# Reading the list of tile and chunk couples eight at a time, as 16-bit numbers

### Which function is being tuned?

```python
# first block, h = relu(layernorm(x))
msg = h[src] + edge_attr_64
agg = segment_sum(msg, dst, N) / maximum(deg, 1)[:, None]
...
# each of three layers
out1 = seg_mean((h @ lin1_w[l].T)[src], dst, n)
out2 = seg_mean((h @ lin2_w[l].T)[dst], src, n)
h = relu(h @ root_w[l].T + root_b[l] + out1 + out2)
```

### What was edited?

The places, chunks and wait counts of eight couples now stand side by side in one row of 18 unsigned 16-bit numbers. Each step loads the row with one instruction, then waits for the chunk and the bank of its last couple, once in eight couples and not once in four. Making the list takes ten more small VectorE instructions over both directions. The semaphore that counts finished couples goes up every four couples, as it did.

```diff
-        self.pair = s.sb("pair", [1, 2, 2 * HOTS, 10], I32)
+        self.list = s.sb("list", [1, 2, STEPS, 2 * STEP + 2], U16)
...
-    def add(self, t, d, n, msg, starts=None):
-
-        at = d * HOTS + n
-        for b in (2 * n, 2 * n + 1):
-            if b >= BATCHES:
-                continue
-            why = "worked out from ranks, clamped to the tables"
-            _, places = self.nc.values_load_multi_w_load_instructions(self.k.pair[0:1, d, b, 4:8], engines=[t.engine], min_val=0, max_val=(8 * BANKS - 1) * D, skip_runtime_bounds_check_because=why)
-            _, chunks = self.nc.values_load_multi_w_load_instructions(self.k.pair[0:1, d, b, 0:4] if starts is None else starts[0:1, b, :], engines=[t.engine], min_val=0, max_val=msg.shape[1] - msg.shape[1] // C, skip_runtime_bounds_check_because=why)
-            _, waits = self.nc.values_load_multi_w_load_instructions(self.k.pair[0:1, d, b, 8:10], engines=[t.engine], min_val=1, max_val=2 * max(CG, G))
+    def add(self, t, d, n, msg, list_of):
+
+        hot = d * HOTS + n
+        if n % (STEP // 8) == 0:
+            i = n // (STEP // 8)
+            why = "places, chunks and counts are clamped or bounded where the list is made"
+            _, at = self.nc.values_load_multi_w_load_instructions(list_of[0:1, i, :], engines=[t.engine], min_val=0, max_val=msg.shape[1], skip_runtime_bounds_check_because=why)
+            within = lambda v, low, high: self.nc.s_assert_within(v, low, high, skip_runtime_bounds_check_because=why)
+            self.places = [within(v, 0, (8 * BANKS - 1) * D) for v in at[0:STEP]]
+            self.chunks = [within(v, 0, msg.shape[1] - msg.shape[1] // C) for v in at[STEP:2 * STEP]]
+            waits = [within(v, 1, 2 * max(CG, G)) for v in at[2 * STEP:]]
             t.wait_ge(self.arrived, waits[0])
             t.wait_ge(self.free, waits[1])
-            t.wait_ge(self.hot, at + 1)
-            for q in range(4):
-                if 4 * b + q < PAIRS:
-                    last = self.nc.tensor.matmul(self.ring[:, bass.ds(places[q], D)], self.oh[:, at % 3, 4 * (b % 2) + q, :], msg[:, bass.ds(chunks[q], D)], start=False, stop=True, skip_group_check=True)
-            last.then_inc(self.done, 1)
+        t.wait_ge(self.hot, hot + 1)
+        for q in range(8):
+            if 8 * n + q < PAIRS:
+                place, chunk = self.places[8 * n % STEP + q], self.chunks[8 * n % STEP + q]
+                add = self.nc.tensor.matmul(self.ring[:, bass.ds(place, D)], self.oh[:, hot % 3, q, :], msg[:, bass.ds(chunk, D)], start=False, stop=True, skip_group_check=True)
+                if q % 4 == 3 or 8 * n + q == PAIRS - 1:
+                    add.then_inc(self.done, 1)
```

More of the change, by code:

```diff
@@ L17 @@
 I32 = mybir.dt.int32
+U16 = mybir.dt.uint16
 ALU = mybir.AluOpType
@@ L38 @@
 HOTS = (PAIRS + 7) // 8
+STEP = 8
+STEPS = (PAIRS + STEP - 1) // STEP
+WIDE = STEPS * STEP
 LAG = (C + J - 1) // 8
@@ L156, in __init__ @@
         self.tables = [nc.dram_tensor(f"sorted{d}", (P * C, w), F32, kind="Internal").ap() for d, w in enumerate((W_ROW, 4))]
-        self.iota = s.sb("iota", [P, 8 * HOTS])
-        self.iota16 = s.sb("iota16", [P, 8 * HOTS], F16)
+        self.iota = s.sb("iota", [P, WIDE])
+        self.iota16 = s.sb("iota16", [P, WIDE], F16)
         self.below = s.sb("below", [P, P], F16)
         self.upto = s.sb("upto", [P, P], F16)
-        self.ones = s.sb("ones", [P, 8 * HOTS])
+        self.ones = s.sb("ones", [P, WIDE])
         self.ones16 = s.sb("ones16", [P, P], F16)
@@ L342, in rank_first @@
         less = s.sb("less", [P, 2, C])
-        iota_i = s.sb("iota_i", [P, 8 * HOTS], I32)
+        iota_i = s.sb("iota_i", [P, WIDE], I32)
         iotap_i = s.sb("iotap_i", [P, 1], I32)
@@ L371, in _ @@
             def _(pool):
-                nc.gpsimd.iota(iota_i[:, :], [[1, 8 * HOTS]], base=0, channel_multiplier=0).then_inc(iota_done, 1)
+                nc.gpsimd.iota(iota_i[:, :], [[1, WIDE]], base=0, channel_multiplier=0).then_inc(iota_done, 1)
                 nc.gpsimd.iota(iotap_i[:, :], [[1, 1]], base=0, channel_multiplier=1).then_inc(iota_done, 1)
@@ L414, in sorted_tables @@
 def sorted_tables(nc, k, so, d, rows_of):
-    W = 8 * HOTS
+    W = WIDE
     HALF = W // 2
@@ L438, in sorted_tables @@
         chunk_i = s.sb("chunk_i", [1, W], I32)
+        fours_i = s.sb("fours_i", [1, W], I32)
+        starts_i = s.sb("starts_i", [1, W], I32)
         last_i = s.sb("last_i", [1, G], I32)
@@ L495, in _ @@
                 ch.link(nc.vector.tensor_scalar(ring_i[:, :], ring_i[:, :], 8 * BANKS - 1, 6, ALU.bitwise_and, ALU.logical_shift_left))
[L496 to L503, removed]
+                by_step = lambda x: x.rearrange("p (b q) -> p b q", q=STEP)
+                ch.link(nc.vector.tensor_scalar(tile_i[:, :], tile_i[:, :], 1 + d * G, None, ALU.add))
+                ch.link(nc.vector.tensor_scalar(fours_i[:, :], chunk_i[:, :], 2, None, ALU.logical_shift_right))
+                ch.link(nc.vector.tensor_scalar(fours_i[:, :], fours_i[:, :], 1 + d * CG, None, ALU.add))
+                for to, width in ((k.list[:, d], D), (so.first_list, W_ROW))[0:2 - d]:
+                    ch.link(nc.vector.tensor_scalar(starts_i[:, :], chunk_i[:, :], width, None, ALU.mult))
+                    nc.vector.tensor_copy(to[:, :, 0:STEP], by_step(ring_i[:, :]))
+                    nc.vector.tensor_copy(to[:, :, STEP:2 * STEP], by_step(starts_i[:, :]))
+                    nc.vector.tensor_copy(to[:, :, 2 * STEP], by_step(fours_i[:, :])[:, :, STEP - 1])
+                    ch.link(nc.vector.tensor_copy(to[:, :, 2 * STEP + 1], by_step(tile_i[:, :])[:, :, STEP - 1]))
                 dve.wait_ge(fetched, 16)
@@ L793, in _ @@
                             rk.prefix(t, r, r % 4)
-                    pr.add(t, 0, n, rows_of, so.first_rows)
+                    pr.add(t, 0, n, rows_of, so.first_list)
             @block.vector
@@ L924, in _ @@
                 for n in range(HOTS):
-                    pr.add(t, 0, n, msg)
+                    pr.add(t, 0, n, msg, k.list[:, 0])
                     if n >= LAG:
@@ L929, in _ @@
                     if n < HOTS:
-                        pr.add(t, 1, n, msg)
+                        pr.add(t, 1, n, msg, k.list[:, 1])
                     if LAG + 3 <= n:
@@ L1556, in __init__ @@
         self.other = s.sb("other", [P, 2, C], I32)
-        self.match = s.sb("match", [P, 2, 8 * HOTS])
-        self.pair = s.sb("pair", [1, 2, 2 * HOTS, 10], I32)
+        self.match = s.sb("match", [P, 2, WIDE])
+        self.list = s.sb("list", [1, 2, STEPS, 2 * STEP + 2], U16)
         self.full = s.sb("full", [1, 2, G], I32)
@@ L1606, in build @@
                 own = m.sb("own", [P, C, W_ROW])
-                so.first_rows = m.sb("first_rows", [1, 2 * HOTS, 4], I32)
+                so.first_list = m.sb("first_list", [1, STEPS, 2 * STEP + 2], U16)
                 sorted_tables(nc, k, so, 0, own)
```

### Where does the old version spend its time?

How to read it: one execution, slowest core, us unless ns; L and a number is a source line. 1 busy time by engine, 2 the same in 40 slices (tenths; PEclk the granted TensorE clock), 3 DMA queues, 4 the chain that set the end, 5 groups by cost and what they waited for, 6 DMA issues and landing times. The chain is left out here.

```text
span 6001.9 us, 64111 instructions
## 1 busy us (share of the span) xinstructions
PE 3785.5 (63%) x14649; PEld 2797.8 (47%) x14649; DVE 2443.5 (41%) x5065; ACT 1172.9 (20%) x3754; POOL 1947.9 (32%) x1771
## 2 busy tenths in 40 slices
PE   6513366659997746775555556766555556766565
PEld 1100244444435635665444445655444455655555
DVE  9849444333367723441222223431222313432223
ACT  0012011112145612222111112222111122222111
POOL 0037588000005757273000066372000075470000
PEclk9755555555598856775666656775666657765656
DMA  0024222005358913450222223440222214530222
GB/s 18 18 70 141 79 37 37 22 25 158 107 137 243 306 38 95 149 158 16 77 78 84 76 62 117 155 130 18 78 84 84 103 25 136 160 111 28 77 79 66
DMA packets 318008, 552.98 MB, mean 92 GB/s; under 512 B 89101, under 2 KB 89419, under 8 KB 317627
## 3 DMA queue, kind: packets, MB, share of 16 engines
q1 hardware_dynamic: 228155, 471.47, 24.0%
q0 software_dynamic: 78400, 52.30, 5.1%
q10 hardware_dynamic: 11200, 25.91, 1.6%
HBM read 267.89 MB, written 281.55 MB: 92 GB/s over the span
## 5 line engine op out<-in xcount | busy, mean ns | idle before, releaser
L732 PE MATMUL layer_ps_ring<-layer_msg,layer_oh 128*128 x7140 | 1478.2, 376 | 1443.5 <-issue 1114.5
L732 PEld LDWEIGHTS layer_ps_ring<-layer_msg,layer_oh 128*128 128x128 f32 x7140 | 1354.3, 281 | 1624.2 <-issue 1612.7
L756 POOL DMA_INDIRECT layer_msg<-m_tab,kept_other x1176 | 1222.7, 1040 | 2095.5 <-POOLq L89 1436.0
L741 ACT ACTIVATE layer_mean<-layer_ps_ring,kept_inv 128x64 f32<-128x64 f32 x2400 | 523.3, 329 | 3187.0 <-PE layer_ps_ring L732 3187.0
L714 DVE TENSOR_TENSOR layer_oh<-kept_lanes,kept_match 128x1024 f32<-128x1024 f32 x450 | 547.5, 1219 | 828.6 <-PE layer_ps_ring L732 828.6
L333 POOL DMA_INDIRECT sorted<-early_pay,early_spot x196 | 206.4, 1053 | 842.7 <-POOLq L89 783.3
L969 DVE COPY layer_m<-layer_ps_w 128x512 f32<-128x512 f32 x200 | 138.1, 691 | 829.2 <-PE layer_ps_w L919 828.4
L732 PE MATMUL edges_ps_ring<-msg_own,edges_oh 128*128 x1190 | 274.1, 406 | 228.7 <-issue 180.6
L732 PEld LDWEIGHTS edges_ps_ring<-msg_own,edges_oh 128*128 128x128 f32 x1190 | 247.7, 308 | 264.0 <-issue 264.0
L756 POOL DMA_INDIRECT msg_own<-h_tab,early_other x196 | 314.1, 1602 | 101.8 <-issue 58.2
L919 PE MATMUL layer_ps_w<-kept_wt,layer_rows_t 128*128 128x256 f32 x800 | 340.1, 600 | 0.3
(11 more groups left out here) (242 smaller groups left out, 4310.7 us busy)
## 6 DMA issues: line engine op xcount, KB each, us to landing
layer_y<-y_tab SPq DMA_DIRECT2D x200, 256.0 KB, 3.6
m_tab<-layer_m SPq DMA_DIRECT2D x100, 512.0 KB, 3.8
layer_turned_in<-t_tab SPq DMA_DIRECT2D x150, 256.0 KB, 3.7
y_tab<-layer_y SPq DMA_DIRECT2D x150, 256.0 KB, 2.1
z_tab<-layer_mean SPq DMA_DIRECT2D x150, 256.0 KB, 2.2
layer_z<-z_tab SPq DMA_DIRECT2D x150, 256.0 KB, 3.0
m_tab<-fin_m SPq DMA_DIRECT2D x50, 512.0 KB
t_tab<-layer_rows_t SPq DMA_DIRECT2D x100, 256.0 KB, 3.0
```

Of the source, the lines that this page charges most:

```text
L732: last = self.nc.tensor.matmul(self.ring[:, bass.ds(places[q], D)], self.oh[:, at % 3, 4 * (b % 2) + q, :], msg[:, bass.ds(chunks[q], D)], ...
L741: last = self.nc.scalar.activation(to[:, j * D:(j + 1) * D], self.ring[:, bank + j * D:bank + (j + 1) * D], ACT.Copy, scale=self.k.inv[:, ...
L756: self.nc.gpsimd.indirect_dma_start(out=to(q), out_offset=None, in_=table, in_offset=bass.IndirectOffsetOnAxis(ap=index(q), axis=0), **({" ...
```

### How long did it take before?

| what | value |
|---|---|
| median of 3 runs | 6005.8 us (6004.01 to 6006.64) |
| the profiled execution's own time | 6003.94 us |
| its span | 6001.9 us |
| TensorE matmul busy | 3785.5 us (63%), 14649 instructions |
| VectorE busy | 2443.5 us (41%) |
| GpSimd busy | 1947.9 us (32%) |
| mean granted TensorE clock | 0.644 |
| VectorE copy L969, 128x512 f32, mean of one | 691 ns |

### Did it help?

Run time went down by 14.6%.

The change takes 5123.9 us (median of four runs, 5122.2 to 5133.0) against 6005.3 us: 0.8535 of the time before, with a 95% interval of 0.8521 to 0.8550, or 881 us less. The prediction was 4880 us, in a range of 4550 to 5250 us.

What follows compares the result with a forecast made beforehand. TensorE's own instruction stream was taken as the bound. Saving 1036 us of idle time and paying 10 us for the list gave 4980 us; 200 us off for the clock and 100 us back gave 4880 us, range 4550 to 5250 us.

Steps and rivals of the forecast that it cites:

- the instruction stream bounds the kernel: Where the change acts, TensorE's own instruction stream sets the time; 1114.5 and 180.6 us of its idle time end at "issue".
- the gap inside a step would go: Between a step's two halves, the gap of 2.00 us, or 4.28 us beside a layer's final products, should go.
- The gaps were taken for three loads and three waits per half: Ahead of each half of a step, three register loads and three waits were taken to make the gaps, 2.00 and 0.68 us.
- the sum's main term: Idle time ahead of the adding products, layers and first edge pass: 80% of 1295 us goes, 1036 us.
- the small remainder of the old gap: Ahead of a step, the gap stays in part, since 18 registers are still fetched there.
- The clock's term: In TensorE's products, denser work should have the higher clock level more often, perhaps 200 us less.
- The 100 us held back for VectorE and the gathers: Where the gaps close, VectorE's one-hot tiles and the gathers come to set the pace, perhaps 100 us back.
- The ten more instructions for the list: In the making of the list, ten more small VectorE instructions cost perhaps 10 us.
- The way to a slower kernel: Loads paid by the register save almost nothing, waits stall each step 0.5 us more: about 6150 us; chance of slower 0.04.

### Why was the prediction right in direction and range, and 244 us off in size?

A step here is eight couples, which TensorE adds in two halves of four; a layer goes through its list in two directions, and from the 26th step of the second on each step also has final products and a transposition ("late" below). The main cause of the 881 us is that TensorE's instruction stream, which set the pace of most steps, lost two things: the register loads between the two halves of a step, and four bounds checks. With the loads of the old kernel only moved ahead of the step the time fell by 538 us; with only the checks left out it fell by 559 us. What the change put in place of the six loads, one load of 18 16-bit registers, is itself slower: 4.25 us in place of 3.74 us. With the sixteen places and chunks as 32-bit numbers in aligned rows, read by one load, and the two wait counts by another, the kernel took 4293 us, 831 us less than the change.

- That the instruction stream bounds the kernel held. Ahead of the products that add couples TensorE sat idle for 1295 us with "issue" as the cause, and every edit that shortened or moved the stream's loads moved the time.
- That the gap inside a step would go held: late in a layer's second direction 4.28 us stood between the halves, and after the change none. The load runs beneath the final products, and a step fell from 12.0 to 7.5 us. Moving the old loads ahead of the step gave 7.9 us.
- The gaps were taken for three loads and three waits per half. That reading missed the checks: two per half, each an arithmetic and an assertion record of 0.151 and 0.018 us, with gaps about 1.1 us in a step. They are why a step with nothing else on the engine fell from 6.65 to 5.56 us, and without them alone it took 5.44 us.
- The step that failed in size is the sum's main term, 80% of 1295 us, or 1036 us of idle time. Measured, the idle time ahead of these products fell from 1443.5 to 768.5 us in the layers and rose from 228.7 to 253.5 us in the first edge pass, the 75 steps of the block ahead of the layers: 650 us in all. The head of a step was taken as the small remainder of the old gap; it is a load of 4.25 us, and of 5.4 us late in a second direction. Early in a direction it leaves 1.85 us of every 5.5 us step idle. In the first edge pass, where the six loads had taken about 3.1 us (0.34 + 1.00 + 2 x 0.33 + 2 x 0.53), the load starts only as the last of the products that rank the edges does, so little runs beneath it, and the pass became 23 us longer.
- The clock's term, 200 us for denser work, was right in direction and too large. TensorE's busy time fell by 237 us, and 650 + 237 = 887 us is near the spans' difference of 879 us, but part of the 237 us has nothing to do with the clock: sixteen records in one block took 3.67 us where two blocks of eight took 1.97 + 1.96 us, both at a granted clock of 0.50 (1.2 GHz). With the old loads only moved ahead of the step, which joins the halves too, the layers' adding products took 1381 us in place of 1478, at a mean clock of 0.650 after 0.644. Taking these 97 us off leaves, as an estimate from these runs, some 140 us for the clock. Late in the first layer's second direction it rose from 0.64 to 0.76, between the two levels of 0.50 and 1.00.
- The 100 us held back for VectorE and the gathers did not come. The waits put down to VectorE's one-hot tiles, of which each step needs one, rose in the layers from 212 to 399 us, but before some 237 us of these the tile had long been ready (almost 12 us early in a direction), and the load filled them. In the other 162 us, nearly all late in the second direction, the tile was finished less than 0.5 us before the step's first product; before the change that held for all 212 us. Waits put down to GpSimd, which issues the gathers, went from 85 to 96 us. The ten more instructions for the list, taken at 10 us, go with a rise of VectorE's busy time by 7 us.
- The way to a slower kernel was that a load might be paid by the register, and that the wait for the eighth couple might stall each step. The 16-bit load did cost that much, 4.25 us for 18 or 0.24 us each. But the kernel ended faster, since late in a second direction much of the load runs beneath products and the checks were gone everywhere; no added stall is seen in the waits put down to the gathers (above) or to ScalarE, which frees the banks (31 us before, none among the longest waits after). The Trainium skill, "Runtime: NRT & Kernel Launch", section "Instruction fetch mechanics", puts a register load (it speaks of loads that the runtime injects) at some 200 ns per register even in bulk. Of the loads here, from SBUF, the trace agrees roughly for the 16-bit list, and not for aligned 32-bit rows, where four took 0.33 us and sixteen 1.10 us, 0.07 to 0.08 us each; there the measurement decides.

With the numbers read by four 32-bit loads of four registers the kernel took 4312 us, and late steps still 7.0 us, with 1.7 us ahead of them put down to the one-hot tile. The tile was finished less than 0.5 us before the first product in 138 of these 150 steps, while the last load had ended some 3 us before it, so there the tile is what ends last. Left open is what an earlier tile would give, and what a 16-bit list on aligned rows would take: width and alignment were changed together.

### What carries over to other kernels?

Where an engine's idle time ends at "issue", read the sequencer's own records on the lines around it, loads, checks and waits with their lengths, before costing a change to them; counting instructions would have said six loads to one, and the trace said 3.74 to 4.25 us. Put the loads of run-time values where the engine still has queued work, here ahead of the whole step rather than between its halves; where no queued work was left to run beneath them, as in the first edge pass, the same move cost 43 us. Leave out checks that a bound elsewhere makes needless. Lay the values out as aligned 32-bit rows: here that was worth 831 us more, nearly as much as all the rest.

### What did the runs show of the hardware?

- A register load's length hung on how the numbers lie and not only on how many there are: four 32-bit registers took 0.33 us in rows spaced by 64 or 16 bytes and 1.00 us on every other row of a list spaced by 40, sixteen in one aligned load 1.10 us, two 0.53 us whether 16-bit or 32-bit, and eighteen 16-bit ones 4.25 us.
- Loads were longer late in a second direction, where the next layer's tables are loaded and stored: in a stretch of the first layer there the load of 18 had a median of 5.44 us, and before the change loads of four went up to 2.3 us. Whether the transfers cause it was not tried.
- The products that add couples took less time in all when they came denser: 1478 us in the layers before, 1313 us with the change, 1220 us with the single 32-bit load, at mean granted clocks of 0.644, 0.666 and 0.695 of full speed over the span. Some 97 us of the first fall came with the joining of the halves and not with the clock.
